# The lead of the output projection over the ffn in the second phase: three tiles in place of two, with five buffers of the normalised tile

## The chip, the cores and the metric

The kernel runs on the 8 cores of one Trainium2 chip, each on its own 2048 of the 16384 token rows. The metric is the device time in microseconds (us) of the slowest core. The engines of a core are TensorE (PE, with its weight loads as PEld), VectorE (DVE), ScalarE (ACT), GpSimd (POOL) and the sync engine's DMA queue (SPq).

## The reference

A layer of windowed attention and a quantised linear layer, each followed by a residual addition and a layer norm without gain:

```
q, k, v = x @ W.T + b                       # 16 heads of 64, rotation over the head axis
attn    = softmax over a 768-wide window of 256-row blocks, @ v, @ Wo.T + bo
x1      = layernorm(x + attn)
xd, wd  = x1 and the ffn weight, each block of 32 rounded to a 6-bit grid times its scale
out     = layernorm(x1 + xd @ wd.T + bias)
```

The width D is 1024, and all inputs are float32. The change lies in the last three lines.

## The kernel before, in words

A core works in two phases. The first, up to about 1068 us, projects q, k and v, runs the attention and leaves the context `ctx` in HBM as two bf16 parts. The second phase, in which the change lies, takes the core's 2048 rows as NT = 16 tiles of 128 rows. A float32 matrix product is made of three bf16 products (high by high, high by low, low by high), so half of a tile's projection, 512 columns of the output, is 8 x 3 = 24 matmuls, and so is half of an ffn tile.

Every engine runs its own loop over slots s = 0 .. NSLOT - 1, with NSLOT = NT + 3 = 19, and the loops are coupled by semaphores alone. Each engine executes its instructions in the order written. In slot s:

- **TensorE** runs the first half of the projection of tile s (`oproj(s, 0)`, L535 to L537, into `po`), the 16 transposes of the quantised tile s-2 (`transpose_xd`, L551, from `xdh` and `xdl` into `pt_hi` and `pt_lo`), the second half of the projection, and both halves of the ffn of tile s-2 (`ffn`, L566 to L568, into `pff`). A half of the projection waits until VectorE has emptied that half of `po`; the transposes wait for the quantised tile; the ffn waits for `xth` and `xtl`, and until VectorE has emptied `pff`.
- **VectorE** takes, in this order: the two halves of `pff` + `z1` of tile s-3 (L866); the first part of the quantisation of tile s-1 (L872, the block maximum, to L887); the first half of `po` plus residual of tile s (L891); the copy of the transposed low part of tile s-2 (`xtl`, L897); the mean and variance of tile s-3 (L836 to L840); the rest of the quantisation of tile s-1 (L902, L907, `xdl` at L742) and the ffn bias (L913); the residual bias of tile s+1 (L853); the second half of `po` plus residual (L918); the mean, variance and inverse for tile s (to L848).
- **ScalarE** takes, in this order: the two sums of tile s-3 (L693, L696); the copy of the transposed high part of tile s-2 (`xth`, L614); root and normalisation of tile s-3 into `ot` (L701, L707); the high part of the quantised tile s-1 (`xdh`, L614); sums, root and normalisation of tile s into `z1`.
- **The sync queue** stores tile s-3, loads the residual of tile s+4, and in every second slot a block of context.

The normalised tile `z1` has four buffers, used in turn by tile number. The tile is written in slot s, quantised in slot s+1 and read for the last time in slot s+3. `xdh`, `xdl`, `xth`, `xtl`, `pt`, `z` and `ot` have two buffers each; `po` and `pff` have one. In the profile the names `z` and `z1` both appear as `z`, and a buffer's number is left out.

The order of the copies among VectorE's work in a slot is this:

```python
            if s < NT:
                ...
                e.tensor_tensor(z[s % 2][:, 0:512], po[:, 0:512], xr[s % 4][:, 0:512],
                                op=ALU.add).then_inc(s_z, 1)
            if 0 <= t2 < NT:
                e.wait_ge(s_t, t2 + 1)
                ...
                e.tensor_copy(xtl[t2 % 2][:], pt[t2 % 2][1][:]).then_inc(s_xtl, 1)
```

Of the kernel before, what the change touches and what calls it, by code (L numbers as in the profile page):

```python
# [9 lines left out]
ALU = mybir.AluOpType  # L10
AX = mybir.AxisListType

D = 1024
H = 16
T = 128
NT = 16
# [5 lines left out]
GP = 20  # L22
KR, QR, VR = 7, 6, 30
NPB = 4
RSTEPS = (0, 1, 4, 2, 3)
MAGIC = 1.5 * 2.0 ** 20

# [115 lines left out]
MASKS = {}  # L143
for _g in range(NC * GP):
    MASKS[_g] = MASKS.get(_g - 1, 0) + masked(_g)
NSLOT = NT + 3


def build_nc():
# [35 lines left out]
    def enter(scope, name, shape, dt=F32, psum=False):  # L185
        g = (nc.psum_tensor if psum else nc.sbuf_tensor)(name, shape, dt)
        t = g.__enter__()
        scope.append(g)
        return t
# [86 lines left out]
    B = []  # L276
# [4 lines left out]
    bob = enter(B, "bob", [128, D])  # L281
    bfb = enter(B, "bfb", [128, D])
    z = [enter(B, f"z{i}", [128, D]) for i in range(2)]
    z1 = [enter(B, f"z1_{i}", [128, D]) for i in range(4)]
    tq = [enter(B, f"tq{i}", [128, D]) for i in range(2)]
    eq = [enter(B, f"eq{i}", [128, D]) for i in range(2)]
    xd = enter(B, "xd", [128, D])
# [66 lines left out]
    s_qt = sem("quant_scaled")  # L354
# [14 lines left out]
    def _(e):  # L369
# [170 lines left out]
        def transpose_xd(t):  # L540
            e.wait_ge(s_qlo, t + 1)
            if t == 0:
                e.wait_ge(s_cfree, NC * 8)
                e.wait_ge(s_lo, NPJ)
            if t >= 2:
                e.wait_ge(s_xth, t - 1)
                e.wait_ge(s_xtl, t - 1)
            for src, dst in ((xdh, pt[t % 2][0]), (xdl, pt[t % 2][1])):
                for kc in range(8):
                    w = slice(kc * 128, (kc + 1) * 128)  # L550
                    ins = e.transpose(dst[:, w], src[t % 2][:, w], identh[:])  # L551
            ins.then_inc(s_t, 1)
# [17 lines left out]

        for s in range(NSLOT):
            if s < NT:
                oproj(s, 0)
            if 0 <= s - 2 < NT:
                transpose_xd(s - 2)
            if s < NT:
                oproj(s, 1)
            if 0 <= s - 2 < NT:
                ffn(s - 2, 0)
                ffn(s - 2, 1)  # L580


    def chunk_places(ev):
# [28 lines left out]
    def _(e):  # L612
# [78 lines left out]
        def sums(src, small, done, u):  # L691

            e.activation(junk[:], src, AF.Identity, bias=0.0, scale=1.0,  # L693
                         accum_out=small[:, 0:1]).then_inc(done, 1)
            e.wait_ge(done, 2 * u + 1)
            e.activation(junk[:], src, AF.Square, bias=0.0, scale=1.0,  # L696
                         accum_out=small[:, 1:2]).then_inc(done, 1)
# [10 lines left out]
                         scale=small[:, 4:5]).then_inc(done, 1)  # L708

        for s in range(NSLOT):  # L710
            t3, t2, t1 = s - 3, s - 2, s - 1
            if 0 <= t3 < NT:
                e.wait_ge(s_y, 2 * t3 + 2)
                e.wait_ge(s_st1, 2 * min(s, NT))
                sums(z1[t3 % 4][:], l2[t3 % 2], s_st2, t3)
            if 0 <= t2 < NT:
                e.wait_ge(s_t, t2 + 1)
                if t2 >= 2:
                    e.wait_ge(s_f, 2 * (t2 - 1))
                ident_act(xth[t2 % 2][:], pt[t2 % 2][0][:]).then_inc(s_xth, 1)  # L720
            if 0 <= t3 < NT:
                root(l2[t3 % 2], s_v2, t3, s_rt2)
                if t3 >= 2:
                    e.wait_ge(s_out[t3 % 2], 16 * (t3 // 2))
                normalise(ot[t3 % 2][:], z1[t3 % 4][:], l2[t3 % 2], s_i2, t3, s_n2)
            if 0 <= t1 < NT:
                e.wait_ge(s_qd, t1 + 1)
                if t1 >= 2:
                    e.wait_ge(s_t, t1 - 1)
                ident_act(xdh[t1 % 2][:], xd[:]).then_inc(s_qhi, 1)  # L730
            if s < NT:
                e.wait_ge(s_z, 2 * s + 2)
                if t3 >= 0:
                    e.wait_ge(s_st2, 2 * t3 + 2)
                sums(z[s % 2][:], l1[s % 2], s_st1, s)
                root(l1[s % 2], s_v1, s, s_rt1)
                normalise(z1[s % 4][:], z[s % 2][:], l1[s % 2], s_i1, s, s_n1)


    @block.vector  # L740
    def _(e):
# [115 lines left out]
        bias_residual(0)  # L857
        bias_residual(1)
        for s in range(NSLOT):
            t3, t2, t1 = s - 3, s - 2, s - 1  # L860
            if 0 <= t3 < NT:
                e.wait_ge(s_zb, t3 + 1)
                for half in range(2):
                    w = slice(half * 512, (half + 1) * 512)
                    e.wait_ge(s_f, 2 * t3 + half + 1)
                    e.tensor_tensor(z1[t3 % 4][:, w], pff[:, w], z1[t3 % 4][:, w],  # L866
                                    op=ALU.add).then_inc(s_y, 1)
            if 0 <= t1 < NT:
                i = t1 % 2
                e.wait_ge(s_n1, t1 + 1)  # L870
                bm, sc, rs = [qs[i][:, 32 * j:32 * j + 32] for j in range(3)]
                e.tensor_reduce(bm.rearrange("p (b o) -> p b o", o=1), s3(z1[t1 % 4][:]), axis=AX.X,  # L872
                                op=ALU.max, apply_absolute_value=True).then_inc(s_qa, 1)
                e.wait_ge(s_qa, 7 * t1 + 1)
                e.tensor_scalar(sc, bm, 1.0 / 7.5, 1e-30, ALU.mult, ALU.max).then_inc(s_qa, 1)
                e.wait_ge(s_qa, 7 * t1 + 2)
                e.reciprocal(rs, sc).then_inc(s_qa, 1)
                e.wait_ge(s_qa, 7 * t1 + 3)
                e.tensor_tensor(s3(tq[i][:]), s3(z1[t1 % 4][:]), bc(rs), op=ALU.mult).then_inc(s_qt, 1)  # L879
                e.wait_ge(s_qt, t1 + 1)  # L880
                e.tensor_single_scalar(eq[i][:].bitcast(I32), tq[i][:].bitcast(I32), 0x7F800000,
                                       ALU.bitwise_and).then_inc(s_qa, 1)
                e.wait_ge(s_qa, 7 * t1 + 4)
                e.tensor_scalar(eq[i][:], eq[i][:], 1.0, MAGIC, ALU.max,
                                ALU.mult).then_inc(s_qa, 1)
                e.wait_ge(s_qa, 7 * t1 + 5)
                e.tensor_tensor(tq[i][:], tq[i][:], eq[i][:], op=ALU.add).then_inc(s_qa, 1)  # L887
            if s < NT:
                e.wait_ge(s_xb, s + 1)
                e.wait_ge(s_o, 2 * s + 1)  # L890
# [4 lines that stand above are left out]
                if t2 >= 2:  # L895
                    e.wait_ge(s_f, 2 * (t2 - 1))
                e.tensor_copy(xtl[t2 % 2][:], pt[t2 % 2][1][:]).then_inc(s_xtl, 1)  # L897
            if 0 <= t3 < NT:
                mean_var(l2[t3 % 2], s_st2, t3, s_m2, s_v2)
            if 0 <= t1 < NT:  # L900
                e.wait_ge(s_qa, 7 * t1 + 6)
                e.tensor_tensor(tq[i][:], tq[i][:], eq[i][:], op=ALU.subtract).then_inc(s_qa, 1)  # L902
            if 0 <= t3 < NT:
                invert(l2[t3 % 2], s_rt2, t3, s_i2)
            if 0 <= t1 < NT:
                e.wait_ge(s_qa, 7 * t1 + 7)
                e.tensor_tensor(s3(xd[:]), s3(tq[i][:]), bc(qs[i][:, 32:64]),  # L907
                                op=ALU.mult).then_inc(s_qd, 1)
                e.wait_ge(s_qhi, t1 + 1)
                if t1 >= 2:  # L910
                    e.wait_ge(s_t, t1 - 1)
                sub(xdl[i][:], xd[:], xdh[i][:]).then_inc(s_qlo, 1)
                e.tensor_tensor(z1[t1 % 4][:], z1[t1 % 4][:], bfb[:], op=ALU.add).then_inc(s_zb, 1)  # L913
            if 2 <= s + 1 < NT:
                bias_residual(s + 1)
            if s < NT:
                e.wait_ge(s_o, 2 * s + 2)
                e.tensor_tensor(z[s % 2][:, 512:D], po[:, 512:D], xr[s % 4][:, 512:D],  # L918
                                op=ALU.add).then_inc(s_z, 1)
                mean_var(l1[s % 2], s_st1, s, s_m1, s_v1)  # L920
                invert(l1[s % 2], s_rt1, s, s_i1)
# [31 lines left out]
    def _(e):  # L953
# [107 lines left out]
        load_ctx(1)  # L1061
        load_ctx(2)
        for s in range(NSLOT):
            t3 = s - 3
            if 0 <= t3 < NT:
                e.wait_ge(s_n2, t3 + 1)
                e.dma_start(out=out_hbm[128 * t3:128 * t3 + 128, :], in_=ot[t3 % 2][:]
                            ).then_inc(s_out[t3 % 2], 16)
            if s < NT:
                e.wait_ge(s_z, 2 * s + 2)  # L1070
                if s + 4 < NT:
                    load_xr(s + 4)
                if s % 2 == 1 and s // 2 + 3 < 8:
                    load_ctx(s // 2 + 3)
# [78 lines left out]
```

## Time and profile before

| what | value |
|---|---|
| time of the kernel before, median of 3 runs | 1450.92 us (1450.83 to 1452.82) |
| the profiled execution, its own time | 1460.71 us |
| its span, core 5, the slowest | 1459.2 us |
| spans of the eight cores | 1446.1 to 1459.2 us |
| busy: PE, DVE, ACT, POOL | 92%, 50%, 49%, 16% of the span |
| mean granted TensorE clock, core 5 | 0.946 |
| HBM traffic | 54.77 MB read, 20.97 MB written |

The profile shows one execution on its slowest core. Times in it run from the start of the span. A busy PE is not PE at its peak, since matmuls overlap: in a dense stretch the record of a matmul of 512 columns lasts 0.38 us while one starts every 0.22 us. So the distance between the starts of two instructions is read here, not their lengths. The granted clock is the share of TensorE's full 2.4 GHz.

### The profile page before, as it was taken

What the parts mean: (1) busy time and instruction counts of PE and PEld (TensorE: products, weight loads), DVE (VectorE), ACT (ScalarE), POOL (GpSimd) and SP (SyncE); (2) the same over time, 40 slices, a digit from 0 to 9 for tenths busy, and PEclk for the clock granted to TensorE, in tenths of its full rate; (3) what the DMA queues carried; (4) which work ended last, traced back from release to release, by engine and by line L of the source; (5) the groups of instructions that cost most, each with busy time, mean ns of one, the idle gap of its engine ahead of it and who ended that gap; (6) DMA issues with size and microseconds to landing.
All of it is one profiled execution on the core that took longest, in us unless ns stands there. A gap on an engine that the chain in (4) does not pass through costs nothing.

```text
span 1459.2 us, 30485 instructions; the slowest of 8 cores (1446.1 to 1459.2 us)
## 1 busy us (share of the span) xinstructions
PE 1336.9 (92%) x11904; PEld 843.4 (58%) x11904; DVE 728.4 (50%) x1076; ACT 707.8 (49%) x1046; POOL 234.3 (16%) x228
## 2 busy tenths in 40 slices
PE   4888889999999999999999999996677999999976
PEld 3545557767766766676775776655433444444432
DVE  2566744344433443343343433444546776776772
ACT  2222245455555555565555556667733344344342
POOL 0133321212122112122121122223200000000000
PEclk8877789999999999999999999998888999999988
DMA  9232230000100000110000000004631222121001
GB/s 272 93 115 55 69 84 23 9 30 24 41 30 9 27 27 9 41 32 22 27 9 27 9 9 17 12 13 145 214 98 58 73 73 85 46 73 44 30 15 44
DMA packets 74735, 77.72 MB, mean 53 GB/s; under 512 B 21600, under 2 KB 59744, under 8 KB 74336
## 3 DMA queue, kind: packets, MB, share of 16 engines
q1 hardware_dynamic: 74592, 75.76, 17.2%
q8 instruction: 96, 1.57, 0.5%
q14 instruction: 47, 0.39, 0.1%
HBM read 54.77 MB, written 20.97 MB: 52 GB/s over the span
## 4 chain that ended last, share of the span: by engine, by line
PE 60%; DVE 15%; ACT 10%; issue 8%; POOL 4%; SPq 1%; DMA 1%; DVEq 1%; ACTq 0%; POOLq 0%
PE pv L495 10%; PE pj L422 8%; PE pj L423 8%; PE pj L424 8%; PE sps L468 6%; PE pj L437 3%; PE pj L439 3%; PE pj L438 3%; POOL pf L948 2%; PE pj L399 2%; ACT pf L658 1%; ACT junk L693 1%; ACT junk L696 1%; ACT z L707 1%; DVE tq L879 1%
## 5 line engine op out<-in xcount | busy, mean ns | idle before, releaser
L742 DVE TENSOR_TENSOR pl<-pf,ph 128x1024 bf16<-128x1024 f32 x160 | 199.4, 1263 | 274.0 <-ACT ph L614 272.0
L948 POOL TENSOR_TENSOR pf<-pf,mask 128x256 f32<-128x256 f32 (+1 forms) x192 | 186.0, 990 | 683.5 <-ACT pf L658 683.5
L614 ACT ACTIVATE ph<-pf 128x1024 bf16<-128x1024 f32 x160 | 165.7, 1055 | 83.7 <-POOL pf L948 83.7
L658 ACT ACTIVATE pf<-sps,killb 128x1024 f32<-128x1024 f32 (+2 forms) x232 | 179.6, 846 | 2.3 <-PE sps L468 2.0
L437 PE MATMUL pj<-wv_hi,xh 128*128 128x256 bf16 x528 | 146.6, 278 | 0.0
L439 PE MATMUL pj<-wv_hi,xl 128*128 128x256 bf16 x528 | 146.3, 277 | 0.0
L438 PE MATMUL pj<-wv_lo,xh 128*128 128x256 bf16 x528 | 146.3, 277 | 0.0
L495 PE MATMUL pv<-ph,va 128*64 128x256 bf16 (+1 forms) x1152 | 107.0, 265 | 29.4 <-DVE pl L742 21.2
L566 PE MATMUL pff<-wf_hi,xth 128*128 128x512 bf16 x256 | 99.8, 390 | 20.7 <-DVE xtl L897 16.9
L422 PE MATMUL pj<-xh,wk_hi 128*128 128x512 bf16 x296 | 114.0, 385 | 0.7 <-DVE xl L742 0.7
L423 PE MATMUL pj<-xl,wk_hi 128*128 128x512 bf16 x296 | 113.7, 384 | 0.0
L424 PE MATMUL pj<-xh,wk_lo 128*128 128x512 bf16 x296 | 113.5, 384 | 0.0
L495 PE MATMUL pv<-ph,ones 128*64 128x256 bf16 (+1 forms) x768 | 102.8, 260 | 0.0
L495 PE MATMUL pv<-pl,ones 128*64 128x256 bf16 (+1 forms) x768 | 102.8, 260 | 0.0
L535 PE MATMUL po<-wo_hi,ctx 128*128 128x512 bf16 x256 | 97.8, 382 | 4.6 <-DVE z L891 4.3
L567 PE MATMUL pff<-wf_lo,xth 128*128 128x512 bf16 x256 | 99.8, 390 | 0.0
L568 PE MATMUL pff<-wf_hi,xtl 128*128 128x512 bf16 x256 | 99.6, 389 | 0.0
L536 PE MATMUL po<-wo_lo,ctx 128*128 128x512 bf16 x256 | 97.8, 382 | 0.0
L537 PE MATMUL po<-wo_hi,ctx 128*128 128x512 bf16 x256 | 97.6, 381 | 0.0
L422 PE MATMUL pj<-xh,wq_hi 128*128 128x512 bf16 x232 | 88.4, 381 | 4.9 <-DVE va L742 3.2
L424 PE MATMUL pj<-xh,wq_lo 128*128 128x512 bf16 x232 | 88.4, 381 | 0.0
L423 PE MATMUL pj<-xl,wq_hi 128*128 128x512 bf16 x232 | 88.4, 381 | 0.0
(153 smaller groups left out, 2397.1 us busy)
## 6 DMA issues: line engine op xcount, KB each, us to landing
xst<-xt SPq DMA_DIRECT2D x20, 512.0 KB, 8.0
xr<-xq SPq DMA_DIRECT2D x16, 512.0 KB, 3.6
out<-ot SPq DMA_DIRECT2D x16, 512.0 KB, 2.7
raw<-wk SPq DMA_DIRECT2D x8, 512.0 KB, 3.6
raw<-wvt SPq DMA_DIRECT2D x8, 512.0 KB, 3.8
wfraw<-wf SPq DMA_DIRECT2D x16, 256.0 KB, 3.5
raw<-wq SPq DMA_DIRECT2D x8, 512.0 KB, 3.4
ctx_scr_hi<-cst_hi SPq DMA_DIRECT2D x64, 64.0 KB, 1.6
```

What stands on the lines that cost most here:

```text
L422: e.matmul(bank, w_hi[:, w], xh[:, xs], start=(kc == 0), stop=False)
L423: e.matmul(bank, w_hi[:, w], xl[:, xs], start=False, stop=False)
L424: ins = e.matmul(bank, w_lo[:, w], xh[:, xs], start=False, stop=(kc == 7))
L437: e.matmul(bank[:, 0:256], xh[:, xs], w_hi[:, w], start=(kc == 0), stop=False)
L438: e.matmul(bank[:, 0:256], xh[:, xs], w_lo[:, w], start=False, stop=False)
L439: ins = e.matmul(bank[:, 0:256], xl[:, xs], w_hi[:, w], start=False, stop=(kc == 7))
L495: ins = e.matmul(pv[q % 2][64 * h:64 * h + 64, o0:o0 + n], lhsT, probs[g % NPB][:, c0:c0 + n], start=(first and p0 == 0 and lhs == 0 and p ...
L566: e.matmul(bank, hi, wf_hi[:, w], start=(kc == 0), stop=False)
L614: return e.activation(dst, src, AF.Identity, bias=bias, scale=1.0)
L658: ins = e.activation(dst[:, :, p0:p0 + n], src[:, :, p0:p0 + n], AF.Exp, bias=killb[:, key:key + 1], scale=1.0)
L742: sub = lambda o, a, b: e.tensor_tensor(o, a, b, op=ALU.subtract)
L948: ins = e.tensor_tensor(p, p, m, op=ALU.mult)
```

## The change

The distance between the projection and the ffn becomes a constant, `LAG`, and is 3 in place of 2. In slot s the transposes, the copies `xth` and `xtl` and the ffn are those of tile s-3, and the second layer norm and the store are those of tile s-4. The number of slots becomes NT + LAG + 1 = 20. The quantisation stays one slot behind the projection. The normalised tile has five buffers in place of four.

```diff
--- before.py
+++ after.py
@@ -22,6 +22,7 @@
 GP = 20
 KR, QR, VR = 7, 6, 30
 NPB = 4
+LAG = 3
 RSTEPS = (0, 1, 4, 2, 3)
 MAGIC = 1.5 * 2.0 ** 20
 
@@ -143,7 +144,7 @@
 MASKS = {}
 for _g in range(NC * GP):
     MASKS[_g] = MASKS.get(_g - 1, 0) + masked(_g)
-NSLOT = NT + 3
+NSLOT = NT + LAG + 1
 
 
 def build_nc():
@@ -281,7 +282,7 @@
     bob = enter(B, "bob", [128, D])
     bfb = enter(B, "bfb", [128, D])
     z = [enter(B, f"z{i}", [128, D]) for i in range(2)]
-    z1 = [enter(B, f"z1_{i}", [128, D]) for i in range(4)]
+    z1 = [enter(B, f"z1_{i}", [128, D]) for i in range(5)]
     tq = [enter(B, f"tq{i}", [128, D]) for i in range(2)]
     eq = [enter(B, f"eq{i}", [128, D]) for i in range(2)]
     xd = enter(B, "xd", [128, D])
@@ -571,13 +572,13 @@
         for s in range(NSLOT):
             if s < NT:
                 oproj(s, 0)
-            if 0 <= s - 2 < NT:
-                transpose_xd(s - 2)
+            if 0 <= s - LAG < NT:
+                transpose_xd(s - LAG)
             if s < NT:
                 oproj(s, 1)
-            if 0 <= s - 2 < NT:
-                ffn(s - 2, 0)
-                ffn(s - 2, 1)
+            if 0 <= s - LAG < NT:
+                ffn(s - LAG, 0)
+                ffn(s - LAG, 1)
 
 
     def chunk_places(ev):
@@ -708,11 +709,11 @@
                          scale=small[:, 4:5]).then_inc(done, 1)
 
         for s in range(NSLOT):
-            t3, t2, t1 = s - 3, s - 2, s - 1
+            t3, t2, t1 = s - LAG - 1, s - LAG, s - 1
             if 0 <= t3 < NT:
                 e.wait_ge(s_y, 2 * t3 + 2)
                 e.wait_ge(s_st1, 2 * min(s, NT))
-                sums(z1[t3 % 4][:], l2[t3 % 2], s_st2, t3)
+                sums(z1[t3 % 5][:], l2[t3 % 2], s_st2, t3)
             if 0 <= t2 < NT:
                 e.wait_ge(s_t, t2 + 1)
                 if t2 >= 2:
@@ -722,7 +723,7 @@
                 root(l2[t3 % 2], s_v2, t3, s_rt2)
                 if t3 >= 2:
                     e.wait_ge(s_out[t3 % 2], 16 * (t3 // 2))
-                normalise(ot[t3 % 2][:], z1[t3 % 4][:], l2[t3 % 2], s_i2, t3, s_n2)
+                normalise(ot[t3 % 2][:], z1[t3 % 5][:], l2[t3 % 2], s_i2, t3, s_n2)
             if 0 <= t1 < NT:
                 e.wait_ge(s_qd, t1 + 1)
                 if t1 >= 2:
@@ -734,7 +735,7 @@
                     e.wait_ge(s_st2, 2 * t3 + 2)
                 sums(z[s % 2][:], l1[s % 2], s_st1, s)
                 root(l1[s % 2], s_v1, s, s_rt1)
-                normalise(z1[s % 4][:], z[s % 2][:], l1[s % 2], s_i1, s, s_n1)
+                normalise(z1[s % 5][:], z[s % 2][:], l1[s % 2], s_i1, s, s_n1)
 
 
     @block.vector
@@ -857,26 +858,26 @@
         bias_residual(0)
         bias_residual(1)
         for s in range(NSLOT):
-            t3, t2, t1 = s - 3, s - 2, s - 1
+            t3, t2, t1 = s - LAG - 1, s - LAG, s - 1
             if 0 <= t3 < NT:
                 e.wait_ge(s_zb, t3 + 1)
                 for half in range(2):
                     w = slice(half * 512, (half + 1) * 512)
                     e.wait_ge(s_f, 2 * t3 + half + 1)
-                    e.tensor_tensor(z1[t3 % 4][:, w], pff[:, w], z1[t3 % 4][:, w],
+                    e.tensor_tensor(z1[t3 % 5][:, w], pff[:, w], z1[t3 % 5][:, w],
                                     op=ALU.add).then_inc(s_y, 1)
             if 0 <= t1 < NT:
                 i = t1 % 2
                 e.wait_ge(s_n1, t1 + 1)
                 bm, sc, rs = [qs[i][:, 32 * j:32 * j + 32] for j in range(3)]
-                e.tensor_reduce(bm.rearrange("p (b o) -> p b o", o=1), s3(z1[t1 % 4][:]), axis=AX.X,
+                e.tensor_reduce(bm.rearrange("p (b o) -> p b o", o=1), s3(z1[t1 % 5][:]), axis=AX.X,
                                 op=ALU.max, apply_absolute_value=True).then_inc(s_qa, 1)
                 e.wait_ge(s_qa, 7 * t1 + 1)
                 e.tensor_scalar(sc, bm, 1.0 / 7.5, 1e-30, ALU.mult, ALU.max).then_inc(s_qa, 1)
                 e.wait_ge(s_qa, 7 * t1 + 2)
                 e.reciprocal(rs, sc).then_inc(s_qa, 1)
                 e.wait_ge(s_qa, 7 * t1 + 3)
-                e.tensor_tensor(s3(tq[i][:]), s3(z1[t1 % 4][:]), bc(rs), op=ALU.mult).then_inc(s_qt, 1)
+                e.tensor_tensor(s3(tq[i][:]), s3(z1[t1 % 5][:]), bc(rs), op=ALU.mult).then_inc(s_qt, 1)
                 e.wait_ge(s_qt, t1 + 1)
                 e.tensor_single_scalar(eq[i][:].bitcast(I32), tq[i][:].bitcast(I32), 0x7F800000,
                                        ALU.bitwise_and).then_inc(s_qa, 1)
@@ -910,7 +911,7 @@
                 if t1 >= 2:
                     e.wait_ge(s_t, t1 - 1)
                 sub(xdl[i][:], xd[:], xdh[i][:]).then_inc(s_qlo, 1)
-                e.tensor_tensor(z1[t1 % 4][:], z1[t1 % 4][:], bfb[:], op=ALU.add).then_inc(s_zb, 1)
+                e.tensor_tensor(z1[t1 % 5][:], z1[t1 % 5][:], bfb[:], op=ALU.add).then_inc(s_zb, 1)
             if 2 <= s + 1 < NT:
                 bias_residual(s + 1)
             if s < NT:
@@ -1061,7 +1062,7 @@
         load_ctx(1)
         load_ctx(2)
         for s in range(NSLOT):
-            t3 = s - 3
+            t3 = s - LAG - 1
             if 0 <= t3 < NT:
                 e.wait_ge(s_n2, t3 + 1)
                 e.dma_start(out=out_hbm[128 * t3:128 * t3 + 128, :], in_=ot[t3 % 2][:]
```

## Rows read from the trace of the kernel before

**Rows 1.** Spans and mean granted clock of two cores.

```profile
core 5: 1459.2 us, clock 0.946
...
core 7: 1447.4 us, clock 0.965
```

**Rows 2.** Timeline of TensorE, slot boundaries: start us, us, engine, line, operation [idle before].

```profile
1149.91 0.38 PE L535 MATMUL po<-wo_hi,ctx 128*128 128x512 bf16 x1
...
1171.52 0.38 PE L535 MATMUL po<-wo_hi,ctx 128*128 128x512 bf16 x1
...
1410.08 0.61 PE L551 MATMUL pt_hi<-identh,xdh 128*128 128x128 bf16 x8
```

**Rows 3.** Windows of core 5: us, PE, PEld, DVE, ACT, POOL busy, PEclk, DMA, GB/s.

```profile
1171.50:1388.00 216.50, 216.44 (x1122) 102.80 (x1121) 158.28 (x265) 96.45 (x138) 0.00 (x0) 1.00 0.17 57
...
1410.00:1432.50 22.50, 13.81 (x66) 6.14 (x64) 14.10 (x24) 7.32 (x10) 0.00 (x0) 0.77 0.06 24
```

**Rows 4.** Timeline of VectorE, slots 4, 5 and 16.

```profile
1150.99 1.22 DVE L872 TENSOR_REDUCE qs<-z 128x32 f32<-128x1024 f32 x1
...
1172.82 1.22 DVE L872 TENSOR_REDUCE qs<-z 128x32 f32<-128x1024 f32 x1
...
1412.75 1.22 DVE L872 TENSOR_REDUCE qs<-z 128x32 f32<-128x1024 f32 x1
...
1418.89 0.68 DVE L897 COPY xtl<-pt_lo 128x1024 bf16<-128x1024 bf16 x1
```

**Rows 5.** Groups of instructions, second phase: busy us, mean ns, idle before.

```profile
L551 PE MATMUL pt_hi<-identh,xdh 128*128 128x128 bf16 x128 | 9.8, 219 | 0.0
```

**Rows 6.** Timeline of VectorE and TensorE: tile 2 quantised, and its transposes.

```profile
1141.22 1.22 DVE L742 TENSOR_TENSOR xdl<-xd,xdh 128x1024 bf16<-128x1024 f32 x1 [1.38 <-ACT xdh L614]
...
1155.09 0.61 PE L551 MATMUL pt_hi<-identh,xdh 128*128 128x128 bf16 x8
```

**Rows 7.** Timeline of TensorE, filling.

```profile
1115.20 0.58 PE L566 MATMUL pff<-wf_hi,xth 128*128 128x512 bf16 x1 [7.80 <-DVE xtl L897]
...
1128.29 0.38 PE L535 MATMUL po<-wo_hi,ctx 128*128 128x512 bf16 x1
```

**Rows 8.** Timelines of the three engines, drain.

```profile
1419.83 0.58 PE L566 MATMUL pff<-wf_hi,xth 128*128 128x512 bf16 x1 [8.69 <-DVE xtl L897]
...
1432.50 0.61 PE L551 MATMUL pt_hi<-identh,xdh 128*128 128x128 bf16 x8
...
1432.77 0.69 DVE L866 TENSOR_TENSOR z<-pff,z 128x512 f32<-128x512 f32 x1 [4.49 <-PE pff L568]
...
1437.27 0.38 PE L566 MATMUL pff<-wf_hi,xth 128*128 128x512 bf16 x1 [3.71 <-ACT xth L614]
...
1449.59 0.69 DVE L866 TENSOR_TENSOR z<-pff,z 128x512 f32<-128x512 f32 x1 [4.49 <-PE pff L568]
...
1454.96 1.24 ACT L707 ACTIVATE ot<-z,l 128x1024 f32<-128x1024 f32 x1 [0.62 <-DVE l L848]
```

**Rows 9.** Timeline of VectorE, filling.

```profile
1087.28 1.22 DVE L872 TENSOR_REDUCE qs<-z 128x32 f32<-128x1024 f32 x1 [1.44 <-ACT z L707]
...
1107.53 1.22 DVE L872 TENSOR_REDUCE qs<-z 128x32 f32<-128x1024 f32 x1 [1.44 <-ACT z L707]
...
1114.27 0.68 DVE L897 COPY xtl<-pt_lo 128x1024 bf16<-128x1024 bf16 x1
...
1126.95 0.69 DVE L866 TENSOR_TENSOR z<-pff,z 128x512 f32<-128x512 f32 x1
...
1128.56 0.69 DVE L866 TENSOR_TENSOR z<-pff,z 128x512 f32<-128x512 f32 x1 [0.92 <-PE pff L568]
...
1149.57 1.30 DVE L866 TENSOR_TENSOR z<-pff,z 128x512 f32<-128x512 f32 x2
```

**Rows 10.** Timeline of VectorE on core 7, drain.

```profile
1419.08 0.69 DVE L866 TENSOR_TENSOR z<-pff,z 128x512 f32<-128x512 f32 x1 [4.49 <-PE pff L568]
...
1437.76 0.69 DVE L866 TENSOR_TENSOR z<-pff,z 128x512 f32<-128x512 f32 x1 [5.61 <-PE pff L568]
```


## The prediction

> **What bounds the kernel now.** The spans of the cores come first: the profiled execution is that of core 5, 1459.2 us [rows 1]; its own time is 1460.71 us, so 1.5 us lie around the span. The change touches only the second phase, which starts at about 1068 us, so I read the timelines of TensorE, VectorE and ScalarE from there on.
>
> I call one pass of the second-phase loops a slot, and read it on two engines. TensorE's slot starts with `oproj(s, 0)`. In the settled stretch it lasts 1171.52 - 1149.91 = 21.61 us without a gap [rows 2], at a granted clock of 1.00, the 2.4 GHz level [rows 3]. VectorE's slot, from one block maximum (L872) to the next, lasts 1172.82 - 1150.99 = 21.83 us [rows 4]. So VectorE sets the pace and TensorE, 0.22 us per slot faster, catches up with it. The two are nearly balanced. TensorE has no wait there, and VectorE waits only for ScalarE, within one tile, as 1.38 us for `xdh` [rows 6].
>
> What a deeper lead could remove is the wait of the transposes (L551) for the quantised tile. There is none: the 128 transposes of the high half have 0.0 us of idle time before them [rows 5]. Tile 2 shows why: its `xdl` is finished at 1141.22 + 1.22 = 1142.44 us, and its transposes start at 1155.09 us, 12.7 us later [rows 6]. A tile already waits for its transposes, not they for it. With the new lead it waits one slot longer.
>
> TensorE's visible gaps in this phase lie at its ends. In the filling, `ffn(0)` waits 7.80 us for the copy `xtl` (L897) [rows 7]. In the drain, `ffn(14)` waits 8.69 us for the same copy, and `ffn(15)` 3.71 us for ScalarE's `xth` [rows 8]. So the question is what the change does to filling and drain.
>
> **The change, part by part.** It issues the same instructions as before: 16 output projections, 16 sets of transposes, 16 ffn tiles, 16 loads of the residual and 16 stores. Only their partners change. In slot s TensorE now takes `transpose_xd(s-3)` and `ffn(s-3)`; VectorE and ScalarE take the copies of tile s-3 and the second layer norm of tile s-4. Quantisation stays at tile s-1. The store of a tile stands one slot later in the sync queue, but at the same place of that slot; its issue only follows the norm and delays nobody. The fifth buffer of `z1` costs no instruction. It keeps the distance between last reader (slot s-1) and writer (slot s) as it was, so it adds no wait and takes none away. I cost it at nothing; were the ring too short, `normalise` would wait for a tile one slot back, but it isn't.
>
> *Filling, slots 0 to 2.* Slots 0 and 1 are unchanged. In slot 2 there is no tile to transpose, so the copy L897 and `ffn(0)` are gone. VectorE's slot 2 then is like its slot 1, 1107.53 - 1087.28 = 20.25 us [rows 9], and block maximum 3 starts at 1107.53 + 20.25 = 1127.78 us.
>
> *Filling, slot 3.* This is what slot 2 was: projection, first transposes, first copies, `ffn(0)`. On TensorE `oproj(3, 0)` may start when the add L891 of slot 2 is done, just as L897 started before, at 1114.3 us [rows 9]. By then the engine has been idle for some 7 us. Even at the price of the longest restart below (2.7 us), first half, transposes and second half are through by about 1130 us, ahead of the copy. If the second half is held until VectorE's slot 2 is over (1126.4 us), its 5.2 us still end at 1131.6. The copy L897 starts 1114.27 - 1107.53 = 6.74 us after the block maximum, so at 1134.52, and `ffn(0)` 1115.20 - 1114.27 = 0.93 us later [rows 7, 9], at 1135.45.
>
> `ffn(0)` took 1128.29 - 1115.20 = 13.09 us before [rows 7]. Bare it is 48 matmuls of 0.216 us (24 in 1155.09 - 1149.91 = 5.18 us, [rows 2, 6]) = 10.4 us; the rest is the restart at the lower granted clock (0.77 over the comparable stretch in the drain, [rows 3]). The same idle ahead of it gives the same 13.1 us: end at 1148.54. Meanwhile VectorE's next slot is ready 1126.95 - 1107.53 = 19.42 us after its block maximum, at 1147.20; its second add L866 waits for `ffn(0)`, 1128.56 - 1128.29 = 0.27 us past the end, so until 1148.81, and block maximum 4 starts 0.61 us later, at 1149.42 us [rows 9]. It was 1150.99 [rows 4]. The new filling is **1.6 us shorter**. Bounds: if `ffn(0)` runs faster, VectorE is free at 1147.20, the maximum follows 1150.99 - 1149.57 = 1.42 us later [rows 4, 9], and the gain is 2.4 us; with a restart half a microsecond dearer it is 1.1 us.
>
> *Settled slots.* From slot 4 each slot has the same work on every engine in the same order as before, and VectorE's 21.83 us stand. Could the longer lead take something out of them? VectorE's waits there are for ScalarE (`xdh`, the sums, the root), inside one tile, and no lead shortens them. If it nevertheless brought VectorE down to TensorE's 21.61, that would be 12 x 0.22 = 2.6 us. I take nothing, with 2.6 as the other bound. So the last block maximum (slot 16) comes at 1412.75 - 1.6 = 1411.2.
>
> *Drain.* Before, two ffn tiles were left when the projections ended: slot 16 ran `ffn(14)`, slot 17 `ffn(15)`. Now three are left: 13, 14 and 15. Slot 16 keeps its shape. Transposes are done at once, but the copy L897 stands behind tile 15's quantisation on VectorE (1418.89 - 1412.75 = 6.14 us after the maximum, [rows 4]), whichever tile it copies, so the wait of 8.69 us stays. Slot 17 is the first in which nothing else runs: transposes, ScalarE's two sums of the tile before, its copy `xth`, and matmuls from 1437.27 us [rows 8], 4.77 us after the transposes started. The next tile's slot is a repetition of it. Its price is read from the second add of tile 14 to that of tile 15: 1449.59 - 1432.77 = **16.8 us** [rows 8]. It is all on the path, since no projection is left to fill it. On core 7 the same distance is 1437.76 - 1419.08 = 18.7 us [rows 10]. The lower bound is a slot with no matmul at the lower clock: 4.77 + 10.4 = 15.1 us.
>
> After the last add the sums, the root, the last normalisation at 1454.96 us [rows 8] and the store are unchanged.
>
> *Sum:* -1.6 + 16.8 = **+15.2 us**, against the 1460.71 us of this execution. The median of the three runs is 1450.92, 9.8 us less. I take that difference for one of the first phase, which isn't touched: the cores of this one execution end between 1446.1 and 1459.2 us, and core 7, 12 us ahead of core 5 at the end, has no faster drain slot [rows 1, 10]. So I add the 15.2 to the median: **1466.1 us**. Bounds: -2.4 + 15.1 = +12.7, with the faster pace +10.1; -1.1 + 18.7 = +17.6, and with the dearer second slot as well +19.5.
>
> **The rivals.**
>
> *Faster: the tiles ready early let the drain run without gaps.* If the copies of a tile were done by the time that TensorE reaches its ffn, the three drain slots would cost bare work: transposes 0.9 (21.61 - 4 x 5.18) and matmuls 10.4, together 3 x 11.3 = 33.8 us. By my sum they cost (1432.50 - 1410.08) + 2 x 16.8 = 56.0 us [rows 2, 8]. That is 22.2 us back, so 15.2 - 22.2 = -7.0, or **1443.9 us**. It decides the sign once 15 of these 22 us go. For it: the idle before the matmuls of the drain is all a wait for copies, of tiles quantised long before. Against it: L897 and `xth` stand at fixed places of the slot on VectorE and ScalarE, behind quantisation and behind the sums of the tile before, and the diff leaves them there. The Trainium skill has a rule that takes this side (Trace Analysis, Identifying Performance Opportunities, Optimization Strategy): the same gap returning for a stretch can mean too few buffers for the next tile. By that rule a fifth buffer could bring this gain; the settled stretch of this trace has no such gap on TensorE, so the trace doesn't agree. Chance 0.02.
>
> *The settled slots shorten to TensorE's pace.* The worth is 2.6 us, +12.6 in all, **1463.5 us**. For it: the balance is within 0.22 us. Against it: the engine that would have to become faster isn't relieved of anything. It would have to be worth over 1.26 us in each slot to cancel the loss. Chance 0.06, and 0.02 for some such mixture that ends within the limit of no change.
>
> *The drain is dearer.* TensorE now runs two slots in a row with 4 us of idle before each ffn. If both take core 7's 18.7 us, the drain is 1.9 + 1.9 us more: +19.0, **1469.9 us**. For it: core 7, and the lower granted clock after each gap. Against it: core 5, and 3.71 us of idle as before. Chance 0.10.
>
> **How the numbers follow.** One drain slot more, in part given back in the filling, at 1463 to 1469 us: 0.80. Dearer drain 0.10, shorter slots 0.06, gain 0.02, no change 0.02. The range of 1462.5 to 1470.0 us takes in the bounds of filling and drain and both slower rivals, and leaves out the case of the gain. Within 0.2% (2.9 us, about what a measurement can tell from no change) lies only the mixture. Slower: 0.96.
>
> **What the profile after would show.** Right: two idle stretches of TensorE of about 7 us each, before `oproj(3, 0)` and before `ffn(0)`, where one of 7.8 was; block maximum 4 some 62.1 us after block maximum 1 (before 63.7); slots of 21.6 and 21.8 us; three gaps of the kind 8.7, 3.7, 3.7 us before the last ffn tiles; L866 pairs 16.8 us apart twice. Wrong: a settled slot clearly under 21.8 us, a copy of tile 13 that ends before the projections do, or a wait of `normalise` for a `z1` buffer. The prediction fails upward if the lower clock lasts longer in the drain.

## The result and the profile after

The changed kernel takes 1467.61 us (median of 4 runs, 1466.47 to 1469.07) against 1451.39 us before (4 runs, 1450.83 to 1452.82): 16.2 us more, a ratio of 1.0111 with a 95% interval from 1.0093 to 1.0128. It is slower, clear of what a measurement can tell. The forecast was 1466.1 us, in a range from 1462.5 to 1470.0. In some executions, of whatever kernel, the cores of one die show a lower granted clock and take longer; all times (medians) and ratios here, and those of the experiments, are taken over the executions without this.

Spans of single executions differ by several microseconds in the first phase. So the second phase is compared by intervals on the clock of one core, which repeat to some tenths where the granted clock is the same: from block maximum 1 to 4 (filling), from 4 to 16 (settled), and from 16 to the last add of the ffn (drain). The profile after is read on core 1, its slowest; line numbers after are higher by one.

The first view is the timeline of VectorE on core 1: start, length in us, instruction. It answers to [rows 4, 8, 9].

```profile
1078.00 1.22 DVE L873 TENSOR_REDUCE qs<-z 128x32 f32<-128x1024 f32 x1 [1.44 <-ACT z L708]
1098.25 1.22 DVE L873 TENSOR_REDUCE qs<-z 128x32 f32<-128x1024 f32 x1 [1.44 <-ACT z L708]
1118.51 1.22 DVE L873 TENSOR_REDUCE qs<-z 128x32 f32<-128x1024 f32 x1 [1.44 <-ACT z L708]
1125.25 0.68 DVE L898 COPY xtl<-pt_lo 128x1024 bf16<-128x1024 bf16 x1
...
1139.55 0.69 DVE L867 TENSOR_TENSOR z<-pff,z 128x512 f32<-128x512 f32 x1 [0.45 <-PE pff L569]
1140.15 1.21 DVE L873 TENSOR_REDUCE qs<-z 128x32 f32<-128x1024 f32 x1
...
1402.54 1.22 DVE L873 TENSOR_REDUCE qs<-z 128x32 f32<-128x1024 f32 x1
1408.68 0.68 DVE L898 COPY xtl<-pt_lo 128x1024 bf16<-128x1024 bf16 x1
...
1422.93 0.69 DVE L867 TENSOR_TENSOR z<-pff,z 128x512 f32<-128x512 f32 x1 [4.49 <-PE pff L569]
...
1439.75 0.69 DVE L867 TENSOR_TENSOR z<-pff,z 128x512 f32<-128x512 f32 x1 [4.49 <-PE pff L569]
...
1454.87 0.69 DVE L867 TENSOR_TENSOR z<-pff,z 128x512 f32<-128x512 f32 x1 [4.49 <-PE pff L569]
```

Filling: 1140.15 - 1078.00 = 62.15 us; before it was 1150.99 - 1087.28 = 63.71. Settled: 1402.54 - 1140.15 = 262.39; before 1412.75 - 1150.99 = 261.76. Drain: 1454.87 - 1402.54 = 52.33; before 1449.59 - 1412.75 = 36.84. So the three moved by -1.56, +0.63 and +15.49 us, together +14.6. What follows the last add got longer too: the span ends 1465.6 - 1454.87 = 10.7 us after it, where it was 1459.2 - 1449.59 = 9.6. The engines' work in it is the same; the last store takes longer from its issue to its landing (the number at the end of the line). Before, on core 5:

```profile
out<-ot SPq DMA_DIRECT2D x1, 512.0 KB, 2.6
```

After, on core 1:

```profile
out<-ot SPq DMA_DIRECT2D x1, 512.0 KB, 3.7
```

Before it takes 2.6 us on all eight cores, after 3.2 to 3.7. Every kernel with a lead of three that is traced here has this longer tail (9.8 to 10.7 us), and none with a lead of two or four (9.2 to 9.7). The cause is open. That makes +15.7 us of the second phase; the last half microsecond lies in the first phase and the scatter of the runs, and the interval of the ratio (13.5 to 18.6 us) holds it.

The second view is the timeline of TensorE on the same core. It answers to [rows 2, 7, 8].

```profile
1105.22 0.59 PE L536 MATMUL po<-wo_hi,ctx 128*128 128x512 bf16 x1 [6.87 <-DVE z L892]
1126.18 0.58 PE L567 MATMUL pff<-wf_hi,xth 128*128 128x512 bf16 x1 [7.80 <-DVE xtl L898]
...
1399.87 0.61 PE L552 MATMUL pt_hi<-identh,xdh 128*128 128x128 bf16 x8
...
1409.64 0.58 PE L567 MATMUL pff<-wf_hi,xth 128*128 128x512 bf16 x1 [8.72 <-DVE xtl L898]
1422.66 0.61 PE L552 MATMUL pt_hi<-identh,xdh 128*128 128x128 bf16 x8
...
1427.43 0.38 PE L567 MATMUL pff<-wf_hi,xth 128*128 128x512 bf16 x1 [3.71 <-ACT xth L615]
1439.48 0.61 PE L552 MATMUL pt_hi<-identh,xdh 128*128 128x128 bf16 x8
...
1444.25 0.38 PE L567 MATMUL pff<-wf_hi,xth 128*128 128x512 bf16 x1 [3.71 <-ACT xth L615]
```

In the filling there are two idle stretches, 6.87 us before `oproj(3, 0)` and 7.80 us before `ffn(0)`, where one of 7.80 stood for the same tile [rows 7]. In the drain there are three, 8.72, 3.71 and 3.71 us, where there were 8.69 and 3.71 [rows 8]. The windows of the three drain slots follow, with the granted clock third from the end. In the last one it is 1.00:

```profile
1409.00:1422.50 13.50, 12.86 (x48) 5.28 (x49) 6.37 (x11) 2.58 (x3) 0.00 (x0) 0.78 0.10 40
1422.50:1439.50 17.00, 13.29 (x67) 6.11 (x66) 2.87 (x8) 4.71 (x7) 0.00 (x0) 0.90 0.08 31
1439.50:1455.00 15.50, 11.55 (x65) 5.49 (x63) 2.99 (x9) 4.71 (x7) 0.00 (x0) 1.00 0.09 35
```

### The profile page after: what moved, and what is told of

The parts are those of the page before. It is cut to its first block, busy times and chain, and to the rows that moved or that the text cites. A ratio compares the mean times of both kernels' runs of the same rounds, so it can differ in the third digit from the quotient of the medians.

```text
span 1465.6 us, 30484 instructions; the slowest of 8 cores (1461.1 to 1465.6 us)
## 1 busy us (share of the span) xinstructions
PE 1319.7 (90%) x11904; PEld 834.1 (57%) x11904; DVE 728.9 (50%) x1076; ACT 708.0 (48%) x1046; POOL 234.3 (16%) x228
## 4 chain that ended last, share of the span: by engine, by line
PE 58%; DVE 16%; ACT 10%; issue 8%; POOL 4%; DMA 1%; SPq 1%; DVEq 1%; ACTq 0%; POOLq 0%
PE pv L496 10%; PE pj L423 8%; PE pj L425 8%; PE pj L424 8%; PE sps L469 6%; PE pj L438 3%; PE pj L440 3%; PE pj L439 3%; POOL pf L949 2%; PE pj L400 2%; ACT pf L659 1%; PE pff L567 1%; ACT junk L694 1%; PE pff L568 1%; PE pff L569 1%
```

## The experiments

The main theory is that of the prediction: the longer lead removes no wait, it leaves one more ffn tile for the end, where nothing covers it, and the filling gives 1.6 us of that back. The rivals are that a longer lead would pay if the copies came in time (A), that the fifth buffer costs (B), that the settled slots got dearer (C), and that the drain's cost is mostly TensorE's lower clock (D). Ratios are to the kernel before, measured beside each experiment.

**1. The fifth buffer alone.** The changed kernel with

```diff
-LAG = 3
+LAG = 2
```

> The change with its lead set back to two tiles: only the fifth buffer of the normalised tile is left of it. Main theory (the loss is one drain slot more, less 1.6 us of the filling): no change against the kernel before, within 0.2% of 1451 us. Rival B (the fifth buffer, or the shift of the tiles laid out behind it, costs): up to the whole 16 us.

1452.0 us, ratio 0.9986 (0.9951 to 1.0021). The timeline of VectorE, core 0:

```profile
1080.74 1.22 DVE L873 TENSOR_REDUCE qs<-z 128x32 f32<-128x1024 f32 x1 [1.44 <-ACT z L708]
...
1144.43 1.22 DVE L873 TENSOR_REDUCE qs<-z 128x32 f32<-128x1024 f32 x1
...
1406.35 1.22 DVE L873 TENSOR_REDUCE qs<-z 128x32 f32<-128x1024 f32 x1
...
1443.07 0.69 DVE L867 TENSOR_TENSOR z<-pff,z 128x512 f32<-128x512 f32 x1 [4.49 <-PE pff L569]
```

That is 63.69, 261.92 and 36.72 us, as before. B is out: the buffer and the tiles moved behind it cost nothing that shows.

**2. One more tile of lead.** `LAG = 4`, with the buffers it needs:

```diff
-LAG = 3
+LAG = 4
...
-    z1 = [enter(B, f"z1_{i}", [128, D]) for i in range(5)]
-    tq = [enter(B, f"tq{i}", [128, D]) for i in range(2)]
-    eq = [enter(B, f"eq{i}", [128, D]) for i in range(2)]
-    xdh = [enter(B, f"xdh{i}", [128, D], BF16) for i in range(2)]
-    xdl = [enter(B, f"xdl{i}", [128, D], BF16) for i in range(2)]
+    z1 = [enter(B, f"z1_{i}", [128, D]) for i in range(6)]
+    tq = [enter(B, "tq", [128, D])] * 2
+    eq = [enter(B, "eq", [128, D])] * 2
+    xdh = [enter(B, f"xdh{i}", [128, D], BF16) for i in range(3)]
+    xdl = [enter(B, f"xdl{i}", [128, D], BF16) for i in range(3)]
...
```

> The lead at four tiles, with six buffers of the normalised tile, three of xdh and xdl, and one each of tq and eq to make room. Main theory: each tile of lead costs one exposed drain slot (15.1 or 16.8 us) and gives back 1.4 to 1.6 us of filling, so some 14 to 15 us more than at a lead of three: about 1482 us, four exposed ffn tiles at the end, block maximum 1 to 5 about 1.5 us shorter than in the changed kernel. Rival C (the settled slots got dearer): the settled slots rise above 21.84 us and carry the loss. Rival B (something paid once): under 1470 us.

1482.16 us (ratio 1.0181, 1.0129 to 1.0234). The medians stand 14.6 us apart from the changed kernel's, the ratios only 10 us, with a wide interval; the three intervals in the traces say 16.0, of which the tail, 9.5 us again, gives back 1.2. The timeline of TensorE on core 1 shows four exposed tiles:

```profile
1408.78 0.59 PE L567 MATMUL pff<-wf_hi,xth 128*128 128x512 bf16 x1 [9.05 <-DVE xtl L898]
1425.78 0.38 PE L567 MATMUL pff<-wf_hi,xth 128*128 128x512 bf16 x1 [3.71 <-ACT xth L615]
1442.59 0.38 PE L567 MATMUL pff<-wf_hi,xth 128*128 128x512 bf16 x1 [3.71 <-ACT xth L615]
1459.41 0.38 PE L567 MATMUL pff<-wf_hi,xth 128*128 128x512 bf16 x1 [3.71 <-ACT xth L615]
```

The drain is 70.02 us, the settled stretch from maximum 4 to 16 261.86, and maximum 1 to 5 takes 82.69 us where the changed kernel takes 83.97. So the filling gives back 1.3 us, a little less than expected. A tile of lead costs a drain slot each time, and the settled slots don't carry it: C is out as the main cause. That `tq` and `eq` have one buffer here left the slots at 21.8 us.

**3 and 4. The copies first, in slots without a projection.** The changed kernel, with its lead set back to two in the first of them. ScalarE's `xth` is moved ahead of the sums of the tile before, and VectorE's `xtl` ahead of the quantisation, only for s >= NT:

```diff
+            if 0 <= t2 < NT and s >= NT:
+                e.wait_ge(s_t, t2 + 1)
+                e.wait_ge(s_f, 2 * (t2 - 1))
+                ident_act(xth[t2 % 2][:], pt[t2 % 2][0][:]).then_inc(s_xth, 1)
             if 0 <= t3 < NT:
                 e.wait_ge(s_y, 2 * t3 + 2)
...
                                     op=ALU.add).then_inc(s_y, 1)
+            if 0 <= t2 < NT and s >= NT:
+                e.wait_ge(s_t, t2 + 1)
+                e.wait_ge(s_f, 2 * (t2 - 1))
+                e.tensor_copy(xtl[t2 % 2][:], pt[t2 % 2][1][:]).then_inc(s_xtl, 1)
             if 0 <= t1 < NT:
...
-            if 0 <= t2 < NT:
+            if 0 <= t2 < NT and s < NT:
...
```

> Lead two; in the slots without a projection VectorE's copy xtl stands ahead of the quantisation and ScalarE's copy xth ahead of the sums. Main theory, from the timeline before: ffn(14) starts about 5.8 us earlier, after an idle of about 3 instead of 8.7 us; ffn(15) starts when tile 15 is quantised and copied, at about 1429.4 on the clock of core 5 before instead of 1437.3; last add 8 to 9.6 us earlier. About 1442.5 us. Rival D (the idle before the copies is really set by something else, such as pff being emptied): no change, 1451 us.

> Lead three with the same two moves. Main theory: the three drain slots lose most of their idle time, but their bare work of 3 x 11.3 us stays on the path: 11 to 13 us under the changed kernel, about 1455.5 us, and still about 13 us over the lead of two with the same moves. Rival A (a longer lead lets the drain run without gaps and then wins): at or under the lead of two with the same moves, about 1444 us. Rival D (clock): what is lost in the drain is mostly the low clock, so the lead of three comes down to the kernel before, 1451 us.

Lead of two: **1440.9 us**, ratio 0.9905 (0.9871 to 0.9939), faster than both kernels. Lead of three: 1454.6 us, ratio 1.0003 (0.998 to 1.0026). TensorE with the lead of two, core 5:

```profile
1406.58 0.40 PE L567 MATMUL pff<-wf_hi,xth 128*128 128x512 bf16 x1 [2.79 <-ACT xth L615]
...
1421.39 0.38 PE L567 MATMUL pff<-wf_hi,xth 128*128 128x512 bf16 x1 [1.71 <-ACT xth L615]
```

and with the lead of three, core 6:

```profile
1405.19 0.38 PE L567 MATMUL pff<-wf_hi,xth 128*128 128x512 bf16 x1 [2.81 <-ACT xth L615]
...
1419.83 0.38 PE L567 MATMUL pff<-wf_hi,xth 128*128 128x512 bf16 x1 [1.54 <-ACT xth L615]
...
1432.78 0.38 PE L567 MATMUL pff<-wf_hi,xth 128*128 128x512 bf16 x1 [1.54 <-ACT xth L615]
```

The idle before the drain's ffn tiles was a wait for copies that stood too late in their engines' order, in both kernels. Taking most of it away cuts the drain from 36.84 to 26.23 us with a lead of two and from 52.33 to 39.03 with three. Even then the lead of three stays 13.7 us behind: the third tile's bare work is on the path whatever the copies do. A is out. A tile that is ready early helps nobody as long as each engine takes its work in a fixed order.

**5 and 6. Each copy alone,** at a lead of three.

> The changed kernel; in the slots without a projection only ScalarE's copy xth is moved ahead of the sums. Main theory: the 8.7 us before ffn(13) stay, since the copy xtl behind the quantisation ends them; ffn(14) and ffn(15) start about 2.1 instead of 4.8 us after their transposes, so 5.3 us less, or 7 where the clock does not fall: last block maximum to last add 45.3 to 47 us instead of 52.3, about 1461.5 us. Rival (the idle of the drain is one wait that only moves elsewhere): unchanged, 1467 us.

> The changed kernel; in the slots without a projection only VectorE's copy xtl is moved ahead of the quantisation. Main theory: ffn(13) then waits for ScalarE's xth behind the two sums, about 3.6 instead of 7.1 us after the last block maximum: 3.5 us less, and up to 2 more from a higher clock; ffn(14) and ffn(15) unchanged. Last block maximum to last add 47 to 49 us, about 1463.5 us. Rival as above: unchanged.

`xth` alone: 1461.34 us, ratio 1.0054 (1.0037 to 1.0071), drain 46.23 us on core 3. The first wait stands and the other two shrink:

```profile
1410.55 0.59 PE L567 MATMUL pff<-wf_hi,xth 128*128 128x512 bf16 x1 [8.67 <-DVE xtl L902]
...
1426.12 0.38 PE L567 MATMUL pff<-wf_hi,xth 128*128 128x512 bf16 x1 [1.54 <-ACT xth L615]
...
1439.07 0.38 PE L567 MATMUL pff<-wf_hi,xth 128*128 128x512 bf16 x1 [1.54 <-ACT xth L615]
```

`xtl` alone: 1464.91 us, ratio 1.0078 (1.0051 to 1.0105). The first wait falls to 5.26 us and is then one for `xth`; the later ones stay, at 3.7 us on core 3. The drain was 50.31 us on core 4 and 48.44 on core 3, so the expected 47 to 49 was somewhat too low for core 4. Both moved gave 13.3 us, the two alone 6.1 and 2.0 to 3.9: behind each copy stood the other.

**7. The price of the clock.** Matmuls nobody reads fill the idle of the drain, so that TensorE stays busy:

```diff
+            else:
+                if s == NT:
+                    e.wait_ge(s_z, 2 * NT)
+                for n in range(36 if s == NT else 14 if s < NT + LAG else 0):
+                    e.matmul(po[:, 0:512], wo_hi[:, 0:128], wo_hi[:, 0:512], start=True, stop=True)
             if 0 <= s - LAG < NT:
```

> The changed kernel with extra matmuls into the unused po in the idle stretches of the drain (36 before ffn(13), 14 each before ffn(14) and ffn(15)); nobody reads their result. It prices the lower clock alone. Theory that the low clock is a small part of the loss: the three ffn tiles run at the 2.4 GHz level, about 2.6 and 1.7 us less for the first two and nothing for the third, which ran at it already: 4.3 us less, 1463 us. Rival D (the clock is most of it): some 10 us less or more.

The same windows on core 1 (granted clock third from the end) and VectorE's last adds. This core's drain starts 5.4 us later than that of the changed kernel, so the slots lie later in the windows:

```profile
1409.00:1422.50 13.50, 12.57 (x59) 5.56 (x58) 11.06 (x18) 4.74 (x8) 0.00 (x0) 1.00 0.09 39
1422.50:1439.50 17.00, 16.28 (x89) 7.70 (x87) 2.87 (x8) 4.71 (x7) 0.00 (x0) 1.00 0.08 32
1439.50:1455.00 15.50, 14.81 (x81) 7.05 (x80) 2.88 (x8) 4.72 (x7) 0.00 (x0) 1.00 0.08 34
```

```profile
1425.65 0.69 DVE L872 TENSOR_TENSOR z<-pff,z 128x512 f32<-128x512 f32 x1 [3.27 <-PE pff L569]
...
1440.80 0.69 DVE L872 TENSOR_TENSOR z<-pff,z 128x512 f32<-128x512 f32 x1 [4.49 <-PE pff L569]
...
1455.93 0.69 DVE L872 TENSOR_TENSOR z<-pff,z 128x512 f32<-128x512 f32 x1 [4.49 <-PE pff L569]
```

The clock is 1.00 throughout, both repeated slots take 15.1 us (1440.80 - 1425.65 and 1455.93 - 1440.80), and the drain is 47.99 us, on every core, instead of 52.33: 4.3 us, as expected. The time is 1464.44 us (ratio 1.0077, 1.0052 to 1.0102). D is out as the main cause: 4.3 of 52 us are clock, and only 1.7 of them belong to the slots repeated by the lead.

**8. Who sets the pace.** The addition of the projection's bias, 1.14 us of VectorE's slot, is moved to GpSimd, on the lead of two with the copies first:

```diff
-        e.wait_ge(s_bb, 32)
-        bias_residual(0)
-        bias_residual(1)
...
-            if 2 <= s + 1 < NT:
-                bias_residual(s + 1)
...
+        e.wait_ge(s_bb, 32)
+        for t in range(NT):
+            e.wait_ge(s_xr[t % 4], 16 * (t // 4 + 1))
+            e.tensor_tensor(xr[t % 4][:], xr[t % 4][:], bob[:], op=ALU.add).then_inc(s_xb, 1)
```

> Lead two, copies first, and the addition of the projection's bias to the residual moved from VectorE (1.14 us of its slot) to GpSimd, which is idle in this phase. Theory that VectorE's chain and not the lead sets the pace: settled slots fall from 21.83 to TensorE's 21.61 us (12 x 0.22 = 2.6 us), filling slots from 20.25 to 19.1: 5 to 6 us under the version with the copies first, about 1435.5 us. Rival (GpSimd's reading stretches VectorE's instructions): settled slots at or above 21.83, no gain or a loss.

1445.24 us, ratio 0.9946 (0.9925 to 0.9967): worse than the copies alone, where 1435.5 was expected. That is a miss, and the rival's case. On core 5 the settled stretch was 262.27 us, not shorter, with slots between 20.70 and 22.85. GpSimd's and VectorE's timelines show one of the reasons:

```profile
1164.33 2.34 POOL L957 TENSOR_TENSOR xr<-xr,bob 128x1024 f32<-128x1024 f32 x1 [19.92 <-DMA xr<-xq]
```

```profile
1155.23 0.16 DVE L853 SCALAR_TENSOR_TENSOR l<-l 128x1 f32<-128x1 f32 x1
...
1164.98 1.71 DVE L853 SCALAR_TENSOR_TENSOR l<-l 128x1 f32<-128x1 f32 x1
```

The same tiny instruction takes 0.16 us alone and 1.71 us while GpSimd adds, and ends at 1166.69, when GpSimd's does (1166.67). Another reason lies before block maximum 1. GpSimd's first additions start right after its last mask of the first phase, beside VectorE's last two `pl`. Together these two take 5.42 us on every core, where they take 2.36 in experiment 3; and from their start to block maximum 1 it is 27.3 to 29.4 us on the eight cores, against 23.4 to 24.3. Experiment 3, core 5:

```profile
1055.61 2.36 DVE L747 TENSOR_TENSOR pl<-pf,ph 128x1024 bf16<-128x1024 f32 x2 [3.37 <-ACT ph L615]
```

This experiment, core 5, VectorE and GpSimd:

```profile
1052.79 5.42 DVE L747 TENSOR_TENSOR pl<-pf,ph 128x1024 bf16<-128x1024 f32 x2 [3.37 <-ACT ph L615]
1051.49 11.42 POOL L957 TENSOR_TENSOR xr<-xr,bob 128x1024 f32<-128x1024 f32 x4
```

**9 and 10. The same addition, timed.** GpSimd's addition for tile t also waits for VectorE's last add of slot t-2, and so falls into VectorE's wait for the sums:

```diff
+            if t >= 2:
+                e.wait_ge(s_z, 2 * t - 2)
```

> Lead two, copies first, the bias addition on GpSimd but started when VectorE's last add of a slot is done, so that its 2.34 us fall into VectorE's wait of 2.65 us for the sums. Theory that GpSimd's instruction holds up VectorE's small instructions while it runs: no stretched instruction is left; VectorE's chain falls to about 20.7 us a slot, TensorE's 21.61 us become the pace, the filling is some 2 us shorter, the last block maximum 3 to 4 us earlier. About 1437 us, against 1440.9 with the copies first alone and 1445 with the untimed addition. Rival (the loss of the untimed version is not that collision): 1440 us or more.

> The same with a lead of three. Main theory: also where TensorE sets the pace a longer lead buys nothing in the settled slots and costs one drain slot of 11.3 to 13.5 us: about 1449.5 us, some 12.5 over the lead of two. Rival A (a longer lead pays once VectorE no longer sets the pace): at or under the lead of two.

The stretching is gone from the slots (L853 takes at most 0.16 us), and VectorE's block maxima come at TensorE's pace, here on core 7 with the lead of two:

```profile
1163.59 1.21 DVE L878 TENSOR_REDUCE qs<-z 128x32 f32<-128x1024 f32 x1
1185.21 1.21 DVE L878 TENSOR_REDUCE qs<-z 128x32 f32<-128x1024 f32 x1
1206.82 1.21 DVE L878 TENSOR_REDUCE qs<-z 128x32 f32<-128x1024 f32 x1
```

Filling, settled stretch and drain are 61.25, 260.32 and 27.58 us with a lead of two, 349.2 together. With three they are 59.29, 260.32 and 39.02, 358.6 together, on core 1; its last block maximum and last add:

```profile
1401.15 1.21 DVE L878 TENSOR_REDUCE qs<-z 128x32 f32<-128x1024 f32 x1
...
1440.17 0.69 DVE L868 TENSOR_TENSOR z<-pff,z 128x512 f32<-128x512 f32 x1 [4.49 <-PE pff L569]
```

Seven cores agree on this drain; on core 7, the slowest, it was 41.67 us, with a granted clock of 0.80 in its second slot where core 1 had 1.00. So the lead of three is some 9.6 us slower on seven cores, and 12.3 on the one with the lower clock, also where TensorE sets the pace, and the settled stretch is the same to 0.01 us. The times were 1441.1 us (ratio 0.9915, 0.9894 to 0.9936) and 1454.2 us (1.0012, 0.9996 to 1.0028), 13.1 us apart.

Both were expected some 4 to 5 us shorter (1437 and 1449.5), and 1441.1 lies where the rival of experiment 9 put it, at 1440 or more. But the slots did what the theory said: from block maximum 1 to 16 the lead of two takes 321.6 us where experiment 3 takes 325.9, and its drain takes 1.4 us more, so the second phase is 2.9 us shorter (349.2 against 352.1). The gain is lost again before block maximum 1: the first two additions are not held back by the added wait, VectorE's last two `pl` take 5.42 us here too, and from their start to block maximum 1 it is 26.8 to 27.3 us on the eight cores, 3 us more than in experiment 3. So it is the same collision, in a place that the added wait doesn't cover.

## Why the prediction was right, and where it was off

- *No wait of the transposes to remove.* Right. They had no idle time before and after, and the lead of two with the fifth buffer is the kernel before.
- *Filling, -1.6 us.* Measured -1.56. The slot without a copy took 20.26 us (20.25 forecast), and `ffn(0)` started 0.93 us after its copy.
- *Settled slots, nothing.* Measured +0.63. Most slots kept 21.83 us. Single ones took 22.03 to 22.19 before and 22.11 to 22.19 after, and there was one more of them; the last took 20.87 instead of 20.70. What stretches these slots isn't settled. The bound on the other side, a gain of 2.6 us, was not approached.
- *Drain, +16.8 us for one more slot.* Measured +15.49. This is the mis-sized term. The first two drain slots came nearly as read, the first 0.4 us longer, the repeated one 16.82 us. The last took 1454.87 - 1439.75 = 15.12 us, as on all eight cores, because TensorE's granted clock was 1.00 in it, after the same 3.71 us of idle. The prediction had this value as its lower bound and took the row of core 5 instead. In experiment 2 all repeated slots took 16.8. What decides between the two isn't known.
- *After the last add, nothing.* Measured +1.1, in the last store. The prediction put this part at nothing, the store with it, without a reason.
- *The sum.* +15.2 forecast, +15.7 from block maximum 1 to the end of the span, +16.2 in the run times. That it came so near is in part luck: the mis-sized slot (-1.7) is made up for by the first drain slot (+0.4), the settled slots (+0.6) and the last store (+1.1). The way there, one exposed slot more less 1.6 us of filling, is what the traces show.
- *The rivals.* The gapless drain did not come. The rule on consistent gaps and buffer counts (the Trainium skill, Perfetto Trace Analysis, Identifying Performance Opportunities, Optimization Strategy) has nothing to work on here: the settled stretch had no gap, and a fifth buffer alone gave 0.9986 (0.9951 to 1.0021). The 22 us that this rival promised were an upper limit in any case: moving both copies gave 13.3 us, for 2.81, 1.54 and 1.54 us of idle are left before the ffn tiles, the latter two little more than the copy of 1.02 us itself. The settled slots did not shorten, and the dearer drain did not come.

## What to carry to other kernels

A longer lead between two stages can take away only a wait of the second stage for its input; look at the idle time before its first instruction, and at how long the input has been ready. Where it didn't wait, in this kernel, each step of lead moved one unit of the last stage from the covered stretch to the uncovered end, less what the filling gave back. The gain lay in the end itself: in slots where one stage has run out, an order made for the full pipeline puts the copies that TensorE waits for behind work that nobody waits for yet, and two copies moved only there were worth 0.95%.

## What the runs showed of the hardware

- A 1-column VectorE instruction of 0.16 us took 1.71 us when it met a GpSimd addition of two 128x1024 float32 tiles, and ended with it. Two VectorE subtractions of 128x1024 float32 took 5.42 us instead of 2.36 beside such GpSimd additions. Started in VectorE's idle time, the same GpSimd instruction (2.36 us) stretched nothing on VectorE.
- After 3.71 us of idle on TensorE the granted clock over a drain slot was 0.90 in some cases and 1.00 in another, in the same kernel and on the same core, a difference of 1.7 us in the slot.
- The last store of 512 KB took 2.6 us from issue to landing with a lead of two or four, and 3.2 to 3.7 us on the eight cores with a lead of three, in the same place of the program.
